# Cross attention with scores by head on half the array, in straight code

**Trace summary.** The page is one execution under the profiler, slowest core; times in us unless marked ns, Lnnn a source line. Parts: engine busy times, 40 slices in busy tenths (PEclk is TensorE's granted clock), DMA queues, the critical chain, the costliest instruction groups (busy, mean ns, idle before and its releaser), DMA issues. The chain is left out here.

```text
span 1372.9 us, 38201 instructions
## 1 busy us (share of the span) xinstructions
PE 1213.3 (88%) x14090; PEld 851.7 (62%) x14090; DVE 809.6 (59%) x1437; ACT 730.7 (53%) x1343; POOL 443.5 (32%) x499
## 2 busy tenths in 40 slices
PE   4475998999999999999999999999987579999997
PEld 2143666666666666666666666666665366777775
DVE  8563665666666766667666666666727974111115
ACT  2342665666666666666666666666664213333332
POOL 4440333433444334443334433333317521000001
PEclk7697999999999999999999999999998678999999
DMA  5686877787877878778888778887500000000000
GB/s 197 127 208 155 159 145 155 159 169 173 169 157 166 174 178 166 152 158 169 183 160 166 162 152 165 181 164 162 117 26 10 0 1 1 23 24 16 15 16 31
DMA packets 132698, 168.53 MB, mean 123 GB/s; under 512 B 39456, under 2 KB 123296, under 8 KB 132512
## 3 DMA queue, kind: packets, MB, share of 16 engines
q1 hardware_dynamic: 132640, 167.77, 57.8%
HBM read 117.88 MB, written 43.54 MB: 118 GB/s over the span
## 5 line engine op out<-in xcount | busy, mean ns | idle before, releaser
L562 DVE TENSOR_REDUCE mx<-maxps 128x1 f32<-128x802 f32 (+1 forms) x512 | 497.4, 988 | 214.5 <-PE maxps L725 208.2
L526 ACT ACTIVATE probs<-score 128x512 f32<-128x512 f32 (+1 forms) x832 | 451.1, 596 | 260.1 <-PE score L747 256.8
L725 PE MATMUL maxps<-kst,qmax 112*128 112x401 bf16 (+1 forms) x1024 | 253.5, 341 | 78.6 <-DMA kst<-k_scr 55.8
L448 POOL TENSOR_TENSOR krest<-kf,kparts 128x400 f32<-128x400 f32 (+1 forms) x128 | 119.9, 936 | 577.6 <-ACT kparts L502 577.4
L765 PE MATMUL pvps<-probs,v 128*32 128x128 f32 x6656 | 271.4, 281 | 0.1
L747 PEld LDWEIGHTS score<-qsc,kst 112*128 112x128 bf16 (+1 forms) x3328 | 223.4, 100 | 69.7 <-issue 4.1
L747 PE MATMUL score<-qsc,kst 112*128 112x128 bf16 (+1 forms) x3328 | 263.1, 221 | 0.8 <-ACT qsc L508 0.4
L725 PEld LDWEIGHTS maxps<-kst,qmax 112*128 112x128 bf16 x1024 | 87.6, 99 | 176.7 <-issue 113.0
L765 PEld LDWEIGHTS pvps<-probs,v 128*32 128x32 f32 x6656 | 158.0, 110 | 44.2 <-issue 2.1
L1298 ACT ACTIVATE hT<-ps_up 128x512 f32<-128x512 f32 x128 | 76.0, 597 | 139.2 <-PE ps_up L1413 139.1
L1364 DVE SCALAR_TENSOR_TENSOR acc<-ps_dn,swe,acc 128x128 f32<-128x128 f32 x128 | 36.0, 344 | 171.9 <-PE ps_dn L1402 154.3
(11 more groups left out here) (160 smaller groups left out, 739.2 us busy)
## 6 DMA issues: line engine op xcount, KB each, us to landing
kst<-k_scr SPq DMA_DIRECT2D x192, 200.2 KB, 5.6
kst<-k_scr SPq DMA_DIRECT2D x192, 200.0 KB, 5.1
ctxT<-in_ctxT SPq DMA_DIRECT2D x32, 800.5 KB, 7.6
k_scr<-kparts SPq DMA_DIRECT2D x64, 300.4 KB, 7.9
k_scr<-kparts SPq DMA_DIRECT2D x64, 300.0 KB, 3.7
qsc<-qmax SPq DMA_DIRECT2D x64, 96.0 KB, 6.1
kst<-in_mask SPq DMA_DIRECT2D x1, 3202.0 KB, 14.0
qmax<-q_scr SPq DMA_DIRECT2D x192, 16.0 KB, 3.6
```

The source lines that it names most:

```text
L448: nc.gpsimd.tensor_tensor(krest[j % 2][:, 0:w], kf[j % 2][:, 0:w], kparts[:, HI, lo:hi], ALU.subtract)\
L526: nc.scalar.activation(probs[(t + p) % 2][0:n, h * 512:h * 512 + 512], score[h][0:n, :], ACT.Exp).then_inc(exp_done, 1)
L562: nc.vector.tensor_reduce(mx2[:, s // 8, s % 8:s % 8 + 1], maxps[s % 2][:, :, 0:MCH[2 * (s // 8)][1]], AX.XY, ALU.max).then_inc(max_red, 1)
L725: last = nc.tensor.matmul(maxps[s % 2][:, c, 0:w], qmax[p][0:ROWS, pair * P:(pair + 1) * P], kst[kb][0:ROWS, pair, lo:lo + w], start=True, ...
```

**Timings so far.**

| | before |
|---|---|
| time, median of 3 runs | 1373.12 us (1372.9 to 1379.39) |
| the profiled execution: its time, its span | 1374.71 us, 1372.9 us |
| TensorE busy, products / weight loads | 1213.3 us (88%) / 851.7 us (62%) |
| VectorE busy | 809.6 us (59%) |
| ScalarE busy | 730.7 us (53%) |
| GpSimd busy | 443.5 us (32%) |
| DMA packets, bytes | 132,698, 168.53 MB |

**Reference program.**

```python
q = _split_heads(query @ Wq.T + bq)
k = _split_heads(key @ Wk.T + bk)
v = _split_heads(value @ Wv.T + bv)
scores = jnp.einsum('bhqd,bhkd->bhqk', q, k) / math.sqrt(DH)
scores = jnp.where(mask[:, None, :, :], scores, jnp.float32(1e-09))
attn = jax.nn.softmax(scores, axis=-1)
x = jnp.einsum('bhqk,bhkd->bhqd', attn, v)
...
x = x + _L0_xattn_ref(_layernorm(x, axis=-1), ctx_1024, ctx_1024, mask_BxSxS2_bf1, ...)
x = x + _L0_attn_ref(_layernorm(x, axis=-1), ...)
x = x + _L0_ffn_ref(_layernorm(x, axis=-1), ...)
```

**Patch.**

- Scores: a score tile is 16 products of 64 rows x 128 keys by 64 queries, one for each head; the two heads of a pair lie in rows 0 to 63 and 64 to 127. Both halves of a tile's scores are one PSUM tensor of two banks, and one exponential of 1,024 columns reads it.
- Maxima: a step is four products, two heads by two pairs, each 64 rows x 64 queries by about 400 keys; one VectorE reduction gives two maxima columns. There are 16 steps a batch as before, spread over 13 slots.
- Queries of all batches lie in SBUF (`qc`), loaded once, where before each batch loaded `qmax` and copied it to `qsc`.
- Keys: rows of one slot stand eight partitions apart. Key parts are stored by one transfer and read by six of a whole batch (before four and twelve, of half batches), into three buffers (before two). The context has three buffers as well.
- GpSimd makes the high key part too, which ScalarE made before.
- Maxima rows go through four products and four small copies a batch (before eight and two).
- All slots are written out in straight code; there is no hardware loop in this path.

The core of the diff:

```diff
+MISC = {-39: ("k", 0), -35: ("k", 1), -34: ("k", 2), -31: ("k", 3), -20: ("v", 0), -14: ("v", 1), -12: ("v", 2),
+        -11: ("v", 3), -4: ("m", 0), 16: ("o", 0)}
+MAX_AT = {-18: (0,), -17: (1, 2), -16: (3,), -15: (4,), -14: (5,), -13: (6, 7), -12: (8,), -11: (9,), -10: (10,),
+          -9: (11, 12), -8: (13,), -7: (14,), -6: (15,)}
+EVAC_M = {-4: (0, 1), -3: (2, 3)}
+SPLIT_M = -5
+LOADS = {-46: "ctx", -28: "k_write", -26: "k_read"}
+FIRST = -26
+TILES = NB * KT
+LAST = TILES + 4
+PRIMED = (("k", 0), ("k", 1), ("k", 2), ("k", 3), ("v", 0), ("v", 1))
...
+        score = ctx.enter_context(nc.psum_tensor("score", [P, 2, 512], F32))
...
-            def max_step(b, s, p, known, kb):
-                pair, half = s % 8, s // 8
-                if s == 0:
-                    pe.wait_ge(qmax_in, b * 96 + 96)
-                if s % 8 == 0:
-                    pe.wait_ge(kst_in[half], b * 96 + 96)
-                if not (known == 0 and s < 2):
+            def max_step(b, s, buf, queries, first):
+                chunk, quad = s // 4, s % 4
+                if not (first and s < 2):
                     pe.wait_ge(max_red, b * 16 + (s - 1))
-                for c in range(2):
-                    lo, w = MCH[2 * half + c]
-                    last = nc.tensor.matmul(maxps[s % 2][:, c, 0:w], qmax[p][0:ROWS, pair * P:(pair + 1) * P],
-                                            kst[kb][0:ROWS, pair, lo:lo + w], start=True, stop=True)
+                    if not isinstance(b, int):
+                        pe.sem_inc(max_begun, 1)
+                lo, w = MCH[chunk]
+                for a in range(2):
+                    rows = slice(64 * a, 64 * a + 64)
+                    for side in range(2):
+                        pair = 2 * quad + side
+                        last = nc.tensor.matmul(maxps[s % 2][64 * side:64 * side + 64, a, 0:w], queries[rows, pair, :],
+                                                kst[buf][rows, pair, lo:lo + w], start=True, stop=True)
                 last.then_inc(max_ready, 1)
 
...
-            def scores(i, t, p, known, kb):
+            def scores(b, t, buf, queries):
+
                 n = keys_of(t)
-                for h in range(2):
-                    if t == 0:
-                        pe.wait_ge(mrow_evac, i * 2 + (h + 1))
-                        pe.wait_ge(qsc_in, i * 32 + 32)
-                    if not (known == 0 and t == 0):
-                        pe.wait_ge(exp_done, i * (2 * KT) + (2 * t + h - 1))
-                    for j in range(4):
-                        pair = 4 * h + j
-                        last = nc.tensor.matmul(score[h][0:n, j * P:(j + 1) * P],
-                                                kst[kb][0:ROWS, pair, t * P:t * P + n],
-                                                qsc[p][0:ROWS, pair * P:(pair + 1) * P],
+                for pair in range(NPAIR):
+                    for a in range(2):
+                        rows = slice(64 * a, 64 * a + 64)
+                        last = nc.tensor.matmul(score[0:n, a, pair * SQ:(pair + 1) * SQ],
+                                                kst[buf][rows, pair, t * P:t * P + n], queries[rows, pair, :],
                                                 start=True, stop=True)
-                    last.then_inc(score_ready, 1)
-
...
-                    if pair % 4 == 0:
-                        pe.wait_ge(exp_done, i * (2 * KT) + (2 * t + r + 1))
-                    last = nc.tensor.matmul(pvps[32 * g:32 * g + PV_W, r * P:(r + 1) * P], v[p][0:n, t, pair, :],
-                                            probs[(t + p) % 2][0:n, pair * P:(pair + 1) * P],
+                    last = nc.tensor.matmul(pvps[32 * g:32 * g + VW, r * P:(r + 1) * P], v[p][0:n, t, pair, :],
+                                            moving[:, pair, :, :],
                                             start=(t == 0 and r == 0), stop=(t == KT - 1), skip_group_check=True)
...
+                def exponentials(tile):
+
+                    if not 0 <= tile < TILES:
+                        return
+                    n = keys_of(tile % KT)
+                    act.wait_ge(score_ready, tile + 1)
+                    if tile >= NPR:
+                        act.wait_ge(pv_done, tile - NPR + 1)
+                    nc.scalar.activation(probs[tile % NPR][0:n, :],
+                                         score[0:n, :, :].rearrange("k a c -> k (a c)"), ACT.Exp).then_inc(exp_done, 1)
+
+                for pos in range(FIRST, LAST):
+                    exponentials(pos)
...
+                for pos in range(FIRST, LAST):
+                    score_tile(pos)
+                    value_tile(pos - 1)
+                    other(pos)
+                    maxima(pos)
...
+            def write_k(b, first):
+
+                if not first:
+                    sp.wait_ge(kst_in, b * 96)
+                sp.wait_ge(k_split, b * 4 + 4)
+                sp.dma_start(k_scr[:, :, :, :, 0:SK].rearrange("s a r p n -> (a r p) s n"),
+                             kparts[:, :, 0:SK]).then_inc(k_scr_in, 16)
+
+            def read_k(b, buf):
+
+                sp.wait_ge(k_scr_in, b * 16 + 16)
+                for j, part in enumerate(K_OF_SLOT):
+                    src = k_scr[part, :, :, :, 0:SK].rearrange("a r p n -> (a r) p n")
+                    sp.dma_start(kst[buf][rows_of(j), :, 0:SK], src).then_inc(kst_in, 16)
...
+                def score_tile(tile):
+
+                    if 0 <= tile < TILES:
+                        b, t = divmod(tile, KT)
+                        if t == 0:
+                            pe.wait_ge(mrow_evac, b + 1)
+                        if tile >= 1:
+                            pe.wait_ge(exp_done, tile)
+                        scores(b, t, b % NB3, queries_of(b))
+
+                def value_tile(tile):
+
+                    if 0 <= tile < TILES:
+                        b, t = divmod(tile, KT)
+                        p_v(b, t, b % 2, tile % NPR, b == 0)
```

More of the change, by code:

```diff
@@ L25 @@
 NSLOT = 6
[L26 to L31, removed]
+MROW0 = 2
+M_ROWS = ((0, 2), (32, 33), (64, 66), (96, 97))
+M_COL = (0, 1, 32)
+KS = 1664
 CH = [(0, 400), (400, 800), (800, 1201), (1201, 1601)]
@@ L35 @@
 NCH = 4
-NKST = 2
+NB3 = 3
+NKF = 3
+NPR = 2
 MID, HI, LO = 0, 1, 2
 Q_OF_SLOT = (1, 1, 0, 0, 2, 0)
-K_PARTS = ((MID, HI), (MID, HI), (HI, LO))
+K_OF_SLOT = (MID, HI, MID, HI, HI, LO)
 VG = [(0, 4), (4, 8), (8, 12), (12, 13)]
@@ L219, in all_true, with batch_at, misc_at, maxima_at @@
         return eng.value_load(self.keep["flag_i"][0:1, 0:1]) == 1
+MISC = {-39: ("k", 0), -35: ("k", 1), -34: ("k", 2), -31: ("k", 3), -20: ("v", 0), -14: ("v", 1), -12: ("v", 2),
[9 more added lines that the diff above has]
+PRIMED = (("k", 0), ("k", 1), ("k", 2), ("k", 3), ("v", 0), ("v", 1))
+def batch_at(pos, off):
+    b = (pos - off) // KT
+    return b if (pos - off) % KT == 0 and 0 <= b < NB else None
+def misc_at(pos):
+    for off, (kind, n) in MISC.items():
+        b = batch_at(pos, off)
+        if b is not None and not (b == 0 and (kind, n) in PRIMED):
+            return kind, b, n
+    return None
+def maxima_at(pos):
+    return [(batch_at(pos, off), step) for off, steps in MAX_AT.items() if batch_at(pos, off) is not None
+            for step in steps]
+def misc_before(pos):
+    for back in range(pos - 1, FIRST - 1, -1):
+        if misc_at(back):
+            return misc_at(back)
+    return "v", 0, 1
 def cross_attention(nc, keep, drams, w, late_in):
@@ L239, in cross_attention @@
         kst = [k[:, :].rearrange("r (a n) -> r a n", a=NPAIR) for k in kst_flat]
[L240 to L245, removed]
+        qc = sb("qc", [P, NPAIR, TOK], BF16)
@@ L246, in cross_attention @@
+        qe = sb("qe", [P, NPAIR, SQ], BF16)
+        v = [sb(f"v{i}", [P, KT, NPAIR, VW], F32) for i in range(2)]
+        probs4 = sb("probs", [P, NPR * NPAIR * P], F32)
+        probs = [probs4[:, i * NPAIR * P:(i + 1) * NPAIR * P] for i in range(NPR)]
+        mx2 = sb("mx2", [P, 4, NPAIR], F32)
         mx = sb("mx", [P, NPAIR], F32)
         mrest = sb("mrest", [P, NPAIR], F32)
-        mparts = sb("mparts", [P, NPAIR, MROWS], BF16)
+        mparts = sb("mparts", [P, 4, 2, 64], BF16)
         oT = sb("oT", [P, 2 * P], F32)
@@ L250, in cross_attention @@
         rec = sb("rec", [P, NPAIR], F32)
-        mask_q = sb("mask_q", [P, SK], U8)
-        mask_k = sb("mask_k", [P, KT, SQ], U8)
-        picked = sb("picked", [P, 2, MW], F32)
         tiny, held = sb("tiny", [P, 1], F32), sb("held", [P, 1], F32)
-        args2 = sb("args", [P, 2 * NPAIR * P], F32)
+        args2 = kst_flat[1][:, 0:4096].bitcast(F32)
         fill, arg = (args2[:, i * NPAIR * P:(i + 1) * NPAIR * P] for i in range(2))
-        score = [psb(f"score{i}") for i in range(2)]
+        q_parts = kst_flat[1][:, 4096:4096 + 3 * TOK].rearrange("p (s n) -> p s n", s=3)
@@ L301, in evacuated @@
             elif kind == "m":
-                eng.wait_ge(mrow_evac, b * 2 + (n + 1))
```

(187 more changed lines are left out.)

279 lines of the change are left out of this document (93 added, 186 removed).

**After the run.** Slower: a run takes 4.1% more time than it did.

The kernel after takes 1429.61 us (median of 4 runs, 1428.02 to 1430.31) against 1373.01 us before: ratio 1.0409, 95% interval 1.0362 to 1.0456. It is 57 us slower, where 1268 us had been forecast.

A forecast was written before the change was run, and what follows sets the result against it. TensorE paces cross attention: 5.2 us of a batch's 29 saved leaves 1.83 us a tile, taken as 1.97 for the score loop; 416 x 0.26 = 108 us less, 1265; with a few microseconds for straight code 1268 us, range 1195 to 1368.

The forecast's parts named there:

- Straight code must be fetched once instead of looped; I allow a few microseconds.: Instruction supply of the kernel written out without its loop: one fetch of the code, allowed a few microseconds.
- Half-array products overlap: TensorE in cross attention: sixteen score products 0.40 us if row halves overlap, a maxima step 0.22 if all quarters do.
- The exponential of a whole tile and the single score buffer: Cross attention: scores wait for the whole exponential, 0.95 to 1.19 us; with scores, drain and signals the loop is some 1.8.
- Waits for keys go: Cross attention: third key buffer and resident queries take most of 20.3 us of key waits in 420, 1.4 a batch.
- The slower rival named in the forecast: Halves do not overlap: sixteen score products 1.06 us, exposed loop 2.4 us a tile, about 1445 us; chance of slower 0.15.
- 3.8 us a batch: TensorE's saving in cross attention from overlapping score and maxima products: 13 x 0.13 + 16 x 0.13 us.

**Why the prediction was wrong.**

The forecast was 1268 us, 105 us faster; the change made the kernel 57 us slower. The main cause is the step from a hardware loop to straight code together with key reads sent in one burst. Once a batch TensorE stops for about 2 us because its next instructions come late: 71.7 us in 33 stalls over the 416 tiles, each of which ends 1.2 to 1.7 us after a packet of the instruction queue, and after most of them the clock stands at half speed for a while. With the six key reads of a batch sent one per slot, and nothing else changed, the kernel took 1337.9 us instead of 1429.6: the stalls fell to 9.2 us, and the same products were busy for 36 us less because the granted clock rose from 0.93 to 0.97. That run is 35 us faster than the kernel before and lies inside the forecast range.

Point by point:

- **"Straight code must be fetched once instead of looped; I allow a few microseconds."** This is the step that failed. The allowance had no working; sending the reads apart gave 92 us back. The kernel after moves 2.31 MB of instructions in 141 packets of queue 8 (before: 35). In the stall looked at, six key reads and a context load, 3.2 MB, had just been sent; the 16 transfer engines were busy throughout, and the instruction packet that ended 1.5 us before TensorE went on had started only 0.85 us before the stall. What holds the packet up within the transfer engines is not shown. By these runs, straight code and a burst of this size are both needed. The looped kernel before moves no packet of queue 8 between 217 and 923 us, so no stall in its loop can be a wait for one. The kernel before with its loop written out, whose key reads go in bursts of half a batch, has no stall that ends like those above: it lost 17 us, with waits for keys of 70.6 us instead of 62.1. Whether the larger burst or the denser instructions (about 1,030 products and weight loads a batch instead of 770) make the difference was not separated. The Trainium skill ("Runtime: NRT & Kernel Launch", section "Instruction fetch mechanics") says that instructions come in blocks of 16 KiB, which agrees with 2.31 MB in 141 packets. It also says that the fetch is mostly hidden, and gives the stall of a taken branch as one reason why kernels prefer full unrolling where possible; with the reads spread that nearly holds (9.2 us), but beside the burst the 71.7 us of stalls contradict it, and the measurement decides.
- **The clock.** The forecast read the kernel before at full clock and carried its rows over without a term for the clock. After, the clock was 0.93 over the tiles' stretch (before: 0.98). Most of the half-speed stretches follow such stalls: in one, 1.7 us of idle time, and shortly after it value products of 1.05 us instead of 0.63. A third of them follow waits for exponentials of about 1.0 us instead.
- **The start of the tiles.** The forecast had no term for it. The first score tile comes at 125.7 us instead of 86.2, 39.5 us of the 57. The query parts now lie in a key buffer, so GpSimd waited 25.0 us for their store and set ones for 11.1 us before it made batch 1's key parts, and the queue had the late weights ahead of batch 1's keys. Putting GpSimd's order right alone gave 6 us, both orders 11.5 us, with the first tile at 102.9 us but a context load then 9.2 us late. The rest of the 39.5 us was not recovered, and no other transfer order was tried.
- **Half-array products overlap.** Right. Sixteen score products take 0.34 us from start to start where eight took 0.53 (0.40 forecast), which is what the Trainium skill ("TensorEngine Tiling (Array Packing)", section "Key Properties") says of tiles working in parallel. A maxima step of four quarter-array products takes 0.29 us against 0.35 for two products before (0.22 forecast): the four quarters save less than forecast. The starts of a step, of the scores and of the values that follow, in the kernel after:

```profile
462.42 0.36 PE L750 MATMUL maxps<-kst,qc 64*64 64x401 bf16 x4
462.71 0.41 PE L769 MATMUL score<-qc,kst 64*128 64x64 bf16 x16
463.05 0.63 PE L786 MATMUL pvps<-probs,v 128*17 128x128 f32 x16
```

- **The exponential of a whole tile and the single score buffer.** The exponential of 1,024 columns takes 1.02 us, inside the forecast 0.95 to 1.19. The loop of scores and exponential is shorter than forecast, 1.53 us a tile in the last batch, whose slots hold nothing else, against 1.8. What was missed is that ScalarE's four copies of maxima rows, about 0.59 us each however few rows, stand between exponentials of two neighbouring slots: leaving out two of them, which makes the maxima a little less exact, took the waits from 61.3 to 31.3 us and the time from 1429.6 to 1390.6 us.
- **Waits for keys go.** Right: 62 us in the tiles' stretch before (40.7 named so, 21.4 named issue that end 0.09 us after a key read lands), none after. That the third key buffer did it, and not the larger reads, was not tried alone.
- **The slower rival named in the forecast**, halves that do not overlap, did not happen, though its 1445 us came near the measured time. The number came out for another reason.

With spread reads, both fill orders and two copies less (the last at some cost in exactness), the kernel took 1295.3 us. So the forecast of TensorE's work was sound in the main: its products took 870 us of the tiles' stretch before and 779 us after with the reads spread, at clocks of 0.98 and 0.97, 91 us less where 3.8 us a batch had made 122. What it left out were the supply of instructions, the clock, the fill and the small copies.

**What to carry to other kernels.**

Before a loop is written out, look at what else the transfer engines do: here a burst of large reads held up TensorE's instructions, and the stall is named issue, not after the transfer. Nor does the name prove a wait for instructions: in the kernel before with its loop written out, 66.7 us of the same name were waits for keys. What landed just before the engine went on tells them apart, a key read 0.09 us ahead or an instruction packet 1.2 to 1.7 us ahead. Sending the same reads one at a time, each after a signal of the consumer, cost nothing here and was worth 92 us of 1430. When buffers are shared to make room, trace the first use of each in the fill, on every queue: moving a wait of 25 us there out of the way gave only 6 us, because the order of the transfers stood behind it.

**What was not expected of the hardware.**

- A stall on TensorE, here mostly of 1.7 to 3.5 us, cost more than its own length through the clock: 62.5 us of stalls removed brought 36 us of faster products with them.
- A copy of one row of 512 columns on ScalarE took 589 ns, as long as the half-tile exponential of 128 rows before (596 ns).
- A kernel with a hardware loop of two batches ran with 35 instruction packets on queue 8, none of them between 217 and 923 us; the same work written out needed 108.
